# Ones-matmuls in two halves, maxima turned in another bank, heads unrolled: one attention kernel, before and after

### What does this kernel compute?

```python
q = _fq_sym(q, axis=-1)
k = _fq_sym(k, axis=-1)
v = _fq_sym(v, axis=2)
attn = jnp.einsum('bhqd,bhkd->bhqk', q, k)
attn = jax.nn.softmax(attn.astype(jnp.float32), axis=-1)
attn = _fq_unsigned(attn, axis=-1)      # round(x / s), s = row maximum / 255
out = jnp.einsum('bhqk,bhkd->bhqd', attn, v)
```

### What was edited?

The four ones-matmuls of 512 columns for a key tile become eight of 256 columns: the first four stand between the two groups of pairs, the other four behind the second group, and the weighted sum moves behind them. Ones-matmuls lag two key tiles instead of one. In the first octet of a unit the order of these works is laid anew, and the maxima of the next unit are turned after the third key tile through the bank `ps_o` instead of through a bank of `ps_a` after the fifth. The partial maxima `mx` get two buffers, VectorE looks for the maxima after three reduces of the octet instead of ahead of them, and GpSimd splits them ahead of its first rounding. The queue of SyncE issues the loads of the second octet's keys ahead of the stores, and spreads the other loads over octets 2 and 3. The loop over heads is unrolled on all engines; the loops over octets stay. The diff, cut:

```diff
-        mx = sb("mx", [P, QB, 2 * NOCT], F32)
+        mx = sb("mx", [P, NC_, QB, 2 * NOCT], F32)
...
         def over(eng, octet):
 
-            for c in range(NC_):
-                octet(0, 1, c, 0, True)
-                with eng.Fori(1, NOCT) as o:
-                    octet(0, 1, c, o, False)
-            with eng.Fori(1, H - 1) as h:
+            for h in range(H):
+                hm = h + 1 if h + 1 < H else None
                 for c in range(NC_):
-                    octet(h, h + 1, c, 0, True)
+                    octet(h, hm, c, 0, True)
                     with eng.Fori(1, NOCT) as o:
-                        octet(h, h + 1, c, o, False)
-            for c in range(NC_):
-                octet(H - 1, None, c, 0, True)
-                with eng.Fori(1, NOCT) as o:
-                    octet(H - 1, None, c, o, False)
+                        octet(h, hm, c, o, False)
...
-            def sums(oct_no, j):
-
-                pe.wait_ge(exp_done, 2 * (oct_no * OCT + j) + 2 + HALVES)
+            def sums(oct_no, j, half):
+                if half == 0:
+                    pe.wait_ge(exp_done, 2 * (oct_no * OCT + j) + 2 + HALVES)
                 for n in range(SUB):
-                    mm = pe.matmul(ps_o[32 * n:32 * n + VT, :], ones_z[:, :], y[:, j, n * 512:(n + 1) * 512], start=False, stop=False)
-                mm.then_inc(z_done, 1)
+                    mm = pe.matmul(ps_o[32 * n:32 * n + VT, half * 256:(half + 1) * 256], ones_z[:, :],
+                                   y[:, j, n * 512 + half * 256:n * 512 + (half + 1) * 256], start=False, stop=False)
+                if half == 1:
+                    mm.then_inc(z_done, 1)
...
             def turn_maxima(h, c):
 
                 pe.wait_ge(m_step, (unit(h, c) + 1) * M_STEPS)
+                if unit(h, c) > 1:
+                    pe.wait_ge(pv_copied, unit(h, c) - 1)
                 pe.sem_inc(passed["pe"], 1)
-                pe.transpose(ps_a[turn_bank()][:, :].bitcast(BF16)[0:SPLITS * QB, 0:P], m_part[:, :, :].rearrange("p s b -> p (s b)"), ident_b[:, :]).then_inc(n_turned, 1)
+                pe.transpose(ps_o[:, :].bitcast(BF16)[0:SPLITS * QB, 0:P], m_part[:, :, :].rearrange("p s b -> p (s b)"), ident_b[:, :]).then_inc(n_turned, 1)
...
-            def between(u, n, j, first, starts):
+            def between(h, c, n, j, first):
 
                 if not first:
+                    sums(n if j >= 2 else n - 1, (j - 2) % OCT, 0)
+                elif j < 2:
+                    if not start(h, c):
+                        sums(n - 1, OCT - 2 + j, 0)
+                elif j == 4:
+                    sums(n, 0, 1)
+                    sums(n, 1, 0)
+                elif j == 5:
+                    sums(n, 2, 0)
+                    sums(n, 2, 1)
+                elif j == 6:
+                    sums(n, 3, 1)
+                    sums(n, 4, 0)
+                elif j == 7:
+                    sums(n, 5, 0)
+
+            def behind(h, c, n, j, first):
+
+                if not first:
+                    sums(n if j >= 2 else n - 1, (j - 2) % OCT, 1)
                     pv(n if j >= 2 else n - 1, (j - 2) % OCT, False, False)
                 elif j < 2:
-                    if not starts:
+                    if not start(h, c):
+                        sums(n - 1, OCT - 2 + j, 1)
                         pv(n - 1, OCT - 2 + j, False, j == 1)
+                elif j == 2:
+                    if not last(h, c):
+                        turn_maxima(*after(h, c))
                 elif j == 3:
-                    if not starts:
-
-                        pe.wait_ge(pv_copied, u)
+                    if not last(h, c):
+                        pe.wait_ge(n_copied, unit(h, c) + 2)
+                    else:
+                        pe.wait_ge(pv_copied, unit(h, c))
                     pv(n, 0, True, False)
+                    sums(n, 0, 0)
                 elif j == 4:
+                    sums(n, 1, 1)
+                    pv(n, 1, False, False)
+                elif j == 5:
                     pv(n, 2, False, False)
-                    sums(n, 1)
-                elif j > 4:
-                    pv(n, j - 2, False, False)
-
-            def behind(u, n, j, first, starts):
-
-                if not first:
-                    sums(n if j else n - 1, (j - 1) % OCT)
-                elif j == 0:
-                    if not starts:
-                        sums(n - 1, OCT - 1)
-                elif j == 3:
-                    pv(n, 1, False, False)
-                    sums(n, 0)
-                elif j == 4:
-                    sums(n, 2)
-                elif j == 5:
-                    sums(n, 3)
-                    sums(n, 4)
-                elif j > 5:
-                    sums(n, j - 1)
+                    sums(n, 3, 0)
+                elif j == 6:
+                    sums(n, 4, 1)
+                    pv(n, 3, False, False)
+                    pv(n, 4, False, False)
+                elif j == 7:
+                    sums(n, 5, 1)
+                    pv(n, 5, False, False)
 
             def octet(hs, hm, c, o, first):
                 u = unit(hs, c)
@@ -650,18 +656,10 @@
                 for j in range(OCT):
                     if j % GRP == 0:
                         pe.wait_ge(ks_in[j // GRP], (n + 1) * 32)
-                    if first and j == TURN_AT + 1 and not last(hs, c):
-
-                        pe.wait_ge(n_copied, u + 2)
                     products(hs, hm, c, o, j, 0)
-                    between(u, n, j, first, start(hs, c))
+                    between(hs, c, n, j, first)
                     products(hs, hm, c, o, j, 1)
-                    if first and j == TURN_AT and not last(hs, c):
-                        if hm is not None:
-
-                            pe.wait_ge(a_reduced, unit(hm, c) * BLOCKS + last_in_bank(4 * (TURN_AT + 1)) + 1 + BANKS)
-                        turn_maxima(*after(hs, c))
-                    behind(u, n, j, first, start(hs, c))
+                    behind(hs, c, n, j, first)
...
-                        if first and (j, half) == (2, 0) and not start(hs, c):
+                        if first and (j, half) == (1, 1) and not start(hs, c):
                             copy_products(u)
-                        if first and (j, half) == (TURN_AT, 1) and not last(hs, c):
+                        if first and (j, half) == (2, 1) and not last(hs, c):
                             copy_maxima(*after(hs, c))
...
             def octet(hs, hm, c, o, first):
+                if first and not last(hs, c):
+                    split_maxima(*after(hs, c))
                 for j in range(OCT):
...
-                vec.tensor_reduce(mx[:, qb, bass.ds(o * 2 + kh, 1)], ps_a[(qb * 2 + kh) % BANKS][:, :], AX.X, ALU.max).then_inc(a_reduced, 1)
+                vec.tensor_reduce(mx[:, c, qb, bass.ds(o * 2 + kh, 1)], ps_a[(qb * 2 + kh) % BANKS][:, :], AX.X, ALU.max).then_inc(a_reduced, 1)
...
             def octet(hs, hm, c, o, first):
-                if first and not last(hs, c):
-                    find_maxima(*after(hs, c))
-                    vec.wait_ge(m_found, unit(*after(hs, c)) + 1)
-                if hm is not None:
-                    for qb in range(QB):
-                        for kh in range(2):
+                for qb in range(QB):
+                    for kh in range(2):
+                        if first and qb * 2 + kh == BANKS and not last(hs, c):
+                            find_maxima(*after(hs, c))
+                        if hm is not None:
                             reduce(hm, c, o, qb, kh)
...
             def run(h, c):
 
-                for g in range(2):
-                    stage(h, c, 0, g)
-                stage(h, c, 1, 0)
+                for o in range(2):
+                    for g in range(2):
+                        stage(h, c, o, g)
                 if not start(h, c):
                     store_out(*((h, 0) if c else (h - 1, NC_ - 1)))
+                stage(h, c, 2, 0)
                 if not last(h, c):
                     store_maxima(*after(h, c))
+                stage(h, c, 2, 1)
+                if not last(h, c):
                     load_q_sum(*after(h, c))
-                if c == 0 and (not isinstance(h, int) or h + 2 < H):
+                stage(h, c, 3, 0)
+                if c == 0 and h + 2 < H:
                     load_k(h + 2)
-                if not isinstance(h, int) or unit(h, c) + 3 < UNITS:
+                stage(h, c, 3, 1)
+                if unit(h, c) + 3 < UNITS:
                     load_q_max(*((h + 2, 0) if c else (h + 1, 1)))
-                stage(h, c, 1, 1)
-                with sp.Fori(2, NOCT) as o:
+                with sp.Fori(4, NOCT) as o:
...
-            for c in range(NC_):
-                run(0, c)
-            with sp.Fori(1, H - 2) as h:
-                for c in range(NC_):
-                    run(h, c)
-            for h in (H - 2, H - 1):
+            for h in range(H):
```

(45 more changed lines are left out.)

### What does the profiler show before the change?

How to read it: one execution, slowest core, us unless ns; L and a number is a source line. 1 busy time by engine, 2 the same in 40 slices (tenths; PEclk the granted TensorE clock), 3 DMA queues, 4 the chain that set the end, 5 groups by cost and what they waited for, 6 DMA issues and landing times. The chain is left out here.

```text
span 8253.6 us, 172634 instructions
## 1 busy us (share of the span) xinstructions
PE 7155.2 (87%) x46660; PEld 1982.4 (24%) x46660; DVE 6006.5 (73%) x9927; ACT 5061.4 (61%) x5034; POOL 4011.6 (49%) x2497
## 2 busy tenths in 40 slices
PE   6773799999999999999999999999999986666666
PEld 4331112222222222222222222222222213323333
DVE  4336899998898989989898898989999203333333
ACT  3441027777777777777777777777777862332222
POOL 0110017676676767667676676767677760000000
PEclk6675569999999999999999999999999996777677
DMA  1221000000101010100000100010000010000000
GB/s 55 71 76 34 13 8 11 14 10 14 16 10 14 10 14 10 16 14 10 14 10 14 16 10 14 10 14 12 14 10 9 9 39 18 16 10 10 10 10 5
DMA packets 570252, 142.98 MB, mean 17 GB/s; under 512 B 437910, under 2 KB 559385, under 8 KB 569242
## 3 DMA queue, kind: packets, MB, share of 16 engines
q1 hardware_dynamic: 570138, 141.87, 9.0%
HBM read 85.35 MB, written 44.04 MB: 16 GB/s over the span
## 5 line engine op out<-in xcount | busy, mean ns | idle before, releaser
L769 DVE TENSOR_REDUCE mx<-ps_a 128x512 f32 (+1 forms) x8192 | 5079.1, 684 | 478.5 <-PE ps_a L555 311.7
L713 ACT ACTIVATE y<-ps_s,scale 128x1024 f32<-128x1024 f32 x4096 | 4349.6, 1110 | 1216.2 <-PE ps_s L563 1208.8
L758 POOL TENSOR_SCALAR p_int<-y 128x2048 f16<-128x2048 f32 x2048 | 3886.3, 1898 | 1797.5 <-ACT y L713 1790.2
L555 PE MATMUL ps_a<-k_max,q_op 48*128 (+1 forms) x8192 | 2883.2, 400 | 130.8 <-DMA q_op<-q_parts_dram 111.2
L563 PE MATMUL ps_s<-q_op,k_sum 54*128 54x512 bf16 x8192 | 2745.8, 388 | 165.6 <-DVE mx L769 52.3
L572 PE MATMUL ps_o<-y,ones_z 128*32 128x512 f32 x16384 | 2200.9, 611 | 0.5 <-ACT y L713 0.5
L563 PEld LDWEIGHTS ps_s<-q_op,k_sum 54*128 54x128 bf16 x8192 | 618.9, 93 | 2961.3 <-ACT y L713 1702.0
L581 PE MATMUL ps_o<-p_int,v_tile 128*32 128x512 f16 x8192 | 829.4, 395 | 15.0 <-POOL p_int L758 14.7
L555 PEld LDWEIGHTS ps_a<-k_max,q_op 48*128 48x128 bf16 x8192 | 641.5, 94 | 401.2 <-issue 371.6
L572 PEld LDWEIGHTS ps_o<-y,ones_z 128*32 128x32 f32 x16384 | 333.6, 108 | 515.3 <-issue 484.4
L581 PEld LDWEIGHTS ps_o<-p_int,v_tile 128*32 128x32 f16 x8192 | 210.2, 93 | 840.7 <-issue 763.4
(11 more groups left out here) (241 smaller groups left out, 3195.3 us busy)
## 6 DMA issues: line engine op xcount, KB each, us to landing
k_sum<-k_sum_dram SPq DMA_DIRECT2D x512, 54.0 KB
k_parts_dram<-k_parts_t SPq DMA_DIRECT2D x96, 128.0 KB
k_sum_dram<-k_parts_t SPq DMA_DIRECT2D x192, 64.0 KB
k_max<-k_parts_dram SPq DMA_DIRECT2D x48, 256.0 KB, 6.1
q_op<-q_parts_dram SPq DMA_DIRECT2D x192, 64.0 KB, 2.2
v_tile<-v_int SPq DMA_DIRECT2D x512, 20.0 KB, 2.1
q_parts_dram<-q_parts_t SPq DMA_DIRECT2D x64, 128.0 KB, 1.9
k_x<-ctx SPq DMA_DIRECT2D x32, 256.0 KB, 2.8
```

Of the source, the lines that this page charges most:

```text
L555: pe.matmul(ps_a[b % BANKS][:, :], q_op[0:MAX_ROWS, c, qb * P:(qb + 1) * P], k_max[:, h % 2, bass.ds(o * (OCT * P) + kh * 512, 512)], star ...
L713: act.activation(y[:, j, half * (QC // 2):(half + 1) * (QC // 2)], ps_s[:, half, :], ACT.Exp, scale=scale[:, j // GRP, j % GRP:j % GRP + 1 ...
L758: pool.tensor_scalar(p_int[:, j % 4, :], y[:, j, :], 255.0, HALF, ALU.mult, ALU.add).then_inc(rounded, 1)
L769: vec.tensor_reduce(mx[:, qb, bass.ds(o * 2 + kh, 1)], ps_a[(qb * 2 + kh) % BANKS][:, :], AX.X, ALU.max).then_inc(a_reduced, 1)
```

### How fast was the old version?

| | before |
|---|---|
| time, median of 3 runs | 8273.41 us (8273.27 to 8276.14) |
| profiled execution, its own time | 8255.33 us |
| its span in the trace | 8253.6 us |
| TensorE busy | 7155.2 us, 87% |
| VectorE busy | 6006.5 us, 73% |
| ScalarE busy | 5061.4 us, 61% |
| GpSimd busy | 4011.6 us, 49% |
| L769, reduces of the maxima, x8192 | 5079.1 us busy, 478.5 us idle before |
| L572, ones-matmuls, x16384 | 2200.9 us busy |

### What did the forecast say?

VectorE almost sets the pace, it and TensorE losing a little over 1 us per loop octet to each other; 225 us from loop octets plus about 110 at boundaries gave 8273 - 335 = 7938, predicted 7940 us, range 7820 to 8170.

### What happened to the run time?

The edit saved 4.0% of the run time.

The kernel after takes 7944.01 us (median of 4 runs, 7941.04 to 7946.56) where the kernel before takes 8273.34: a ratio of 0.9602, 95% interval 0.9585 to 0.9618, or 329 us. The profiled execution took 7941.04 us, its span is 7939.3 us.

What follows compares the result with a forecast made beforehand.

Steps and rivals of the forecast that it cites:

- the unit boundaries: Where one unit passes to the next: the k_sum wait gone and shorter first octets, together about 110 us gained.
- Loop octet: In octets making maxima: halved ones-matmuls recover a little over 1 us that VectorE and TensorE lose to each other, 225 us.
- the 20.0 us: Forecast time of a loop octet after the change, from 21.07 us: 1.07 x 210 = 225 us gained.
- under 19.9 us: TensorE's need alone per octet: 19.1 us for eight key tiles, plus twice four constant matmuls at most 0.40 us each.
- Wait for key operands: At the unit boundary: the k_sum wait, 40.6 us from 1600 to 6750 us, should go, loads no longer queueing behind stores.
- Unrolled heads: Loop over heads: unrolling adds code to fetch, left at nothing.
- Earlier search and turn: First octet of each unit: earlier search and turn of the maxima take perhaps 2 us more off, an estimate.
- The other side's case: Ones-matmuls: 256-column half takes 0.75 us, key tile 0.4 more, loop octet about 22.5, kernel about 8500 us; slower chance 0.08.

### Why was the prediction right in the time and wrong in its parts?

The forecast was 7940 us and 7944 were measured. The direction and the mechanism in the loop octets held, but two terms were off in opposite directions, and the total hides it: 225 us were forecast from the loop octets and 110 from the unit boundaries; about 140 and 190 came. That the total came within 4 us is luck.

**The main cause.** The 329 us (8273 to 7944) have two sources, and each was shown by taking it back. With the ones-matmuls of the loop octets in one piece again the kernel lost 139 us (ratio to the kernel before 0.9771, against 0.9602 with the whole change). The boundary made the rest, above all by the key loads ahead of the stores, without which 182 us were lost, and the unrolled heads, without which 110 us were lost. These losses add up to more than 329 us because the parts lean on each other: put into the old kernel alone, the halves gained only 100 us; TensorE then reached the late key load sooner and waited 64.4 us for it in place of 40.6, which is some 24 of the 40 us that are missing there.

**Loop octet: cause right, size wrong.** The prediction said that VectorE and TensorE lose a little over 1 us an octet to each other through the single 1.0 us block of ones-matmuls, and that halves recover it. The octet did fall, from 21.07 to 20.40 us, and with the one piece put back it was 21.02. The step that failed is the 20.0 us: it let an octet with maxima run almost at the need of TensorE alone, put at under 19.9 us from the last head. That need was read rightly: in the last head of the kernel after an octet takes 19.82 us, a tile 2.43 (split work costs 0.04 us more) and each of two sets of constant matmuls 0.21. Where maxima are made, the crossing from one turn of the octet loop to the next takes 0.53 us on top, and the sum did not have it: 8 x 2.43 + 0.42 + 0.53 = 20.39 us. In the loop octets of the kernel before that crossing took 0.21 us more than a tile (2.81 against 2.60), so only part of it could have been read ahead. The last head goes round the same loop without that loss, so the jump alone does not make it; why it comes with the maxima stays open.

**Wait for key operands: right, too small.** The prediction took the 40.6 us that TensorE's waits showed. The octet with the wait was 4.9 us longer than a loop octet, about 64 us in the 13 heads that have it. Of the 4.9, 3.3 are the standstill; behind it TensorE ran for 3.4 us at a granted clock of 0.50, which by estimate (half of them) is the other 1.6. In a head where 6.8 us at 0.50 followed a wait of 3.2, the octet was 6.0 us longer. The prediction had no term for the clock. In the new kernel with its shorter first octet the old order of the queue costs far more, 7.9 us of standstill in the first unit of a head in place of 3.3. With that order the chain of stores starts only when the first group of weighted sums is done, and issuing it takes 13 us before the key load goes out.

**Unrolled heads: wrong.** The prediction left them at nothing but more code. The end of the head loop cost about 3.3 us a head in the kernel before, by the account of its octets, 2.1 us of it visible as VectorE's idle time without a releaser ahead of the search; where the first octet behind it ran at full clock throughout, the head's start was 0.9 us shorter. With the loop back in the new kernel TensorE stood still for 3.6 us a head and ran the next 5.7 us at half clock: 6.8 us a head.

**Earlier search and turn: right in size, not in cause.** 2 us off each first octet were forecast; its 3.0 us beyond a loop octet became 1.1. The old order of that octet's work, put back, cost 1.0 us a unit. The search ahead of the first reduce, put back, cost nothing (ratio to the kernel before 0.9608, against 0.9602). The remaining 0.9 us or so a unit, some 28 us, belongs to no part that was tried; it may come from several together, and stays open.

**The other side's case**, that a half of 256 columns would take 0.75 us and a tile 0.4 us longer, did not occur: the four ones-matmuls of a half hold TensorE for 0.57 us, against 1.00 for the four of 512 columns, and a tile takes only 0.04 us longer.

### What carries over to other kernels?

Where two engines are each near their limit and share a few buffers, look for the longest single block of work between two handovers; cutting it and spreading it costs little if the number of switches stays the same. Then read each boundary octet against a steady one, jump by jump, the loop's own crossing too, and look at the granted clock behind each standstill: a wait in the list of waits is not all that it costs (3.3 of 4.9 us here). A late load behind stores is a debt that grows as the work ahead of it gets faster, so move it first.

### What did the runs show of the hardware?

In the kernel after most units take 164.3 us, but every fourth or so takes 165.9. In one of these the windows of its first octet show the clock (us, PE, PEld, DVE, ACT, POOL busy, PEclk, DMA share, GB/s):

```profile
1834.24:1843.68 9.44, 8.44 (x83) 2.55 (x86) 9.33 (x17) 8.45 (x11) 7.47 (x10) 1.00 0.07 10
1843.68:1847.33 3.65, 3.65 (x32) 0.88 (x25) 2.48 (x4) 2.10 (x2) 3.29 (x2) 0.53 0.08 20
```

The granted clock is 0.53 for 3.65 us, near the 1.2 GHz level, and 1.00 before. Ahead of it TensorE was busy for 8.44 us of 9.44; in the last 3.8 us (1839.6 to 1843.4) it had only pairs of score and maxima matmuls and one transpose, with waits of 0.16 to 0.32 us between them. The next unit, of 164.3 us, runs the same work at 1.00 (1999 to 2012 us). That a first octet with such short waits is followed by the lower clock, and 1.6 us longer, in some units and not in others, was not expected; what decides it is not shown.

In the kernel before, the lower clock follows the standstills at the boundaries as well: 3.4 us at 0.50 behind a wait of 3.3 us, 6.8 behind one of 3.2. It makes 140 us between 1600 and 6100 us there and 20 in the kernel after, so removing a wait also removed the slow stretch behind it.
